# Pre-LN layer with a mixture of experts: sorting the tokens by expert in DRAM instead of running all experts on all tokens

**Profiler page.** One profiled execution on the slowest core, in us unless ns is written; L12 is line 12 of the kernel. 1 busy time (PEld: TensorE's weight loads), 2 busy tenths in 40 slices (PEclk: granted clock), 3 DMA queues, 4 the chain that ended last, 5 costly groups with the idle time before them and its releaser, 6 DMA issues.

```text
span 1828.0 us, 30504 instructions
## 1 busy us (share of the span) xinstructions
PE 1789.1 (98%) x10433; PEld 1579.0 (86%) x10433; DVE 1206.7 (66%) x2463; ACT 930.3 (51%) x1486; POOL 505.0 (28%) x876
## 2 busy tenths in 40 slices
PE   5989999999999999999999999999899999999998
PEld 4779888898988889898888989888789999999998
DVE  6676766767576676757667575764766676766664
ACT  5544545545454554545455454544554545454553
POOL 1341422324132232413233141321323131323220
PEclk9999999999999999999999999999999999999999
DMA  5000000000000000000000000002010101001010
GB/s 170 2 12 12 11 11 11 23 0 23 11 11 21 2 23 0 23 11 11 23 0 23 0 23 11 11 12 76 24 35 24 46 23 38 31 23 46 23 35 24
DMA packets 29585, 43.12 MB, mean 24 GB/s; under 512 B 1495, under 2 KB 24622, under 8 KB 29550
## 3 DMA queue, kind: packets, MB, share of 16 engines
q1 hardware_dynamic: 29454, 42.41, 7.0%
q0 software_dynamic: 96, 0.26, 0.2%
HBM read 25.89 MB, written 16.78 MB: 23 GB/s over the span
## 4 chain that ended last, share of the span: by engine, by line
PE 93%; DVE 3%; POOL 1%; ACT 1%; issue 1%; DMA 1%; SPq 0%; DVEq 0%; ACTq 0%; POOLq 0%
PE bank L222 90%; PE bank L1178 2%; PE bank L1310 1%; PE bank L1246 1%; DMA h_w_f<-in_L_attn_h_w_dram 1%; POOL lnw L425 1%; DVE stats L740 0%; PE bank L1329 0%; ACT h_w_hi L521 0%; DVE G_lo L721 0%; DVE work L745 0%; DVE h L1119 0%; POOL work L469 0%; ACT G L536 0%; ACT fm_w_hi L521 0%
## 5 line engine op out<-in xcount | busy, mean ns | idle before, releaser
L531 ACT ACTIVATE G_hi<-bank,cols 128x512 fp32r<-128x512 f32 x384 | 265.1, 690 | 521.2 <-PE bank L222 521.1
L721 DVE TENSOR_TENSOR G_lo<-G,G_hi 128x512 fp32r<-128x512 f32 x384 | 335.0, 876 | 272.4 <-ACT G L536 272.4
L536 ACT ACTIVATE G<-bank,cols 128x512 f32<-128x512 f32 x384 | 262.5, 683 | 5.9 <-DVE G_lo L721 5.9
L415 POOL TENSOR_TENSOR lnw<-stats 128x4 f32<-128x4 f32 x76 | 17.9, 235 | 802.4 <-DVE stats L740 762.0
L222 PE MATMUL bank<-nT_hi,h_w_lo 128*128 128x512 f32 x512 | 205.2, 401 | 4.1 <-DVE nT_lo L721 1.9
L222 PE MATMUL bank<-G_hi,h_w_lo 128*128 128x512 f32 x512 | 200.1, 391 | 1.9 <-DVE G_lo L721 1.9
L222 PE MATMUL bank<-nT_lo,h_w_hi 128*128 128x512 f32 x512 | 201.8, 394 | 0.0
L222 PE MATMUL bank<-nT_hi,h_w_hi 128*128 128x512 f32 x512 | 201.1, 393 | 0.0
L222 PE MATMUL bank<-G_lo,h_w_hi 128*128 128x512 f32 x512 | 199.7, 390 | 0.0
L222 PE MATMUL bank<-G_hi,h_w_hi 128*128 128x512 f32 x512 | 199.6, 390 | 0.0
L702 ACT CAST H_hi<-h 128x512 fp32r<-128x512 f32 x128 | 79.4, 620 | 192.6 <-DVE h L1119 151.3
(11 more groups left out here) (190 smaller groups left out, 4500.5 us busy)
## 6 DMA issues: line engine op xcount, KB each, us to landing
xin<-in_L_attn_x_dram SPq DMA_DIRECT2D x16, 512.0 KB, 3.5
x_between_phases<-resid SPq DMA_DIRECT2D x16, 512.0 KB, 2.7
x<-x_between_phases SPq DMA_DIRECT2D x16, 512.0 KB, 4.4
out_dram<-y SPq DMA_DIRECT2D x16, 512.0 KB, 3.2
h_w_f<-in_L_attn_h_w_dram SPq DMA_DIRECT2D x4, 1024.0 KB, 11.2
fm_w_f<-in_L_attn_fm_w_dram SPq DMA_DIRECT2D x2, 1024.0 KB, 13.2
e<-in_L_ffn_rW_dram SPq DMA_DIRECT2D x2, 512.0 KB
e<-in_L_ffn_rW_dram SPq DMA_DIRECT2D x1, 1024.0 KB
```

Of the source, the lines that this page charges most:

```text
L415: g.tensor_tensor(w[2], me, mo, ALU.add).then_inc(done, 1)
L531: a.activation(G[0][:, slot, :], upB[u % 2][:, :], ACT.Gelu, bias=col(B1[j], ht))
L536: a.activation(G32[:, u % 2, :], upB[u % 2][:, :], ACT.Gelu, bias=col(B1[j], ht)).then_inc(s["gelu_done"], 1)
L721: return v.tensor_tensor(dst, src, hi.bitcast(F32), ALU.subtract)
```

**Timings so far.**

| | us |
|---|---|
| median of 3 executions (1828.22 to 1831.39) | 1828.56 |
| the profiled execution's own time | 1828.0 (its span) |
| TensorE (PE) busy | 1789.1 (98%) |
| VectorE (DVE) busy | 1206.7 (66%) |
| ScalarE (ACT) busy | 930.3 (51%) |
| GpSimd (POOL) busy | 505.0 (28%) |
| share of PE in the chain that ended last | 93% |
| bytes moved by DMA | 43.12 MB, mean 24 GB/s |

**Reference program.**

```python
x = L0_attn_x                                   # (4, 2048, 256)
def attn(x):
    n  = ln(x)
    W1 = gelu(n @ h1_w1 + h1_b1) @ h1_w2 + h1_b2   # inner width 1024
    W2 = gelu(n @ h2_w1 + h2_b1) @ h2_w2 + h2_b2
    t  = tril(W1 @ W2.T) @ n
    x1 = x + ln(gelu(t))
    return x + gelu(ln(x1) @ fm_w1 + fm_b1) @ fm_w2 + fm_b2
x = x + attn(layernorm(x))

def ffn(X):                                     # E = 8 experts, K = 2, inner width 128
    shared = silu(X @ sW1 + sb1) @ sW2 + sb2
    act = sqrt(softplus(X @ routing_W.T + expert_bias))
    top_vals, top_idx = top_k(act, 2)
    combine = sum(one_hot(top_idx, 8) * top_vals[..., None], axis=-2)
    hdn = silu(einsum('nd,edh->enh', X, rW1) + rb1)
    y = einsum('enh,ehd->end', hdn, rW2) + rb2
    return shared + einsum('ne,end->nd', combine, y)
out = x + ffn(layernorm(x))
```

**Change tried.** The routing of a block (normalisation of x2, logits, top 2, and a running count of tokens per expert by a prefix matmul) moves into the attention stage, three blocks behind. GpSimd writes each token's normalised row twice, by indirect DMAs of 128 rows, into DRAM regions, one for each expert and each half of the tokens. Before that, ACT issues eight DMAs that fill all of both region tensors (tokens and outputs, each of 73,728 rows of 1 KB) with zeros, in the middle of block 0; GpSimd's first scatter waits for the first four. The expert stage runs 80 tiles of 256 rows, at most the number of tiles that the regions can need: each tile loads its rows, picks its expert's weights by an index read from SBUF into a register, and stores its outputs to DRAM. A third stage computes the combine weights, runs the shared expert over the 16 blocks, gathers each token's two expert outputs by indirect DMAs of GpSimd (8 for each block), and adds them up on DVE.

```diff
+SLOTS = 256
+GROUP_BLOCKS = 8
...
+    TOP = 2
+    GROUPS = NBLK // GROUP_BLOCKS
...
+    REGION_TILES = GROUP_BLOCKS * TOKENS_PER_BLOCK // SLOTS
+    REGIONS = GROUPS * UNITS
+    TILES_A_GROUP = TOP * REGION_TILES + EXPERTS
+    NT = GROUPS * TILES_A_GROUP
...
+    xs_rows = nc.dram_tensor("tokens_by_expert", (REGIONS * REGION_TILES * SLOTS, D), F32, kind="Internal").ap()
+    ys_rows = nc.dram_tensor("outputs_by_expert", (REGIONS * REGION_TILES * SLOTS, D), F32, kind="Internal").ap()
+    xs_tiles = xs_rows.rearrange("(r p s) d -> p r s d", p=P, s=2)
+    ys_tiles = ys_rows.rearrange("(r p s) d -> p r s d", p=P, s=2)
...
+                def load_xs(tau):
+                    q = tau % 4
+                    if tau >= 4:
+                        sp.wait_ge(b["bT_ps"], tau - 3)
+                    if tau == 0:
+                        sp.wait_ge(b["tables_ready"], 1)
+                    if tau == TILES_A_GROUP:
+                        sp.wait_ge(b["tables_ready"], 2)
+                        sp.wait_ge(r["scattered"], 16 * TOP * TILES * NBLK)
+                    offset_of[tau] = sp.value_load(offs_i[0:1, tau:tau + 1], min_val=0,
+                                                   max_val=REGIONS * REGION_TILES - 1)
+                    sp.dma_start(xs_ring[q][:, :, :],
+                                 xs_tiles[:, bass.ds(offset_of[tau], 1), :, :].rearrange("p r s d -> p (r s) d"))\
+                      .then_inc(b[f"xs_loaded{q}"], 16)
+                def store_y(tau):
+                    q = tau % 4
+                    sp.wait_ge(b["y_formed"], tau + 1)
+                    sp.dma_start(ys_tiles[:, bass.ds(offset_of.pop(tau), 1), :, :].rearrange("p r s d -> p (r s) d"),
+                                 y_ring[:, q, :, :]).then_inc(b[f"y_stored{q}"], 16)
...
+                def scatter(j, first, last):
+                    if first == 0:
+                        pool.wait_ge(r["r_idx"], j + 1)
+                        g.tensor_tensor(ptouch[:, 4:8], C_HALF, C_HALF, ALU.add)
+                    for n in range(first, last):
+                        g.indirect_dma_start(xs_rows[:, :], bass.IndirectOffsetOnAxis(ap=idx_cur[:, n:n + 1], axis=0),
+                                             xr_of(j)[:, n % TILES, :], None).then_inc(r["scattered"], 16)
...
+                def iteration(i, routes, scatters):
+                    norm_t_b(i - 1)
+                    norm_t_c(i - 1)
+                    norm_n_a(i + 1)
+                    if scatters:
+                        scatter(i - 3, 0, TILES)
+                    norm_n_b(i + 1)
+                    if scatters:
+                        scatter(i - 3, TILES, 2 * TILES)
+                    norm_n_c(i + 1)
+                    if routes:
+                        r_norm_a(i - 2)
+                    norm_t_a(i)
+                    if routes:
+                        r_norm_b(i - 2)
...
+                pool.wait_ge(r["padded"], 16 * 2 * GROUPS)
+                with pool.Fori(3, NBLK - 1) as i:
+                    iteration(i, True, True)
...
+                def w1_lo_in(tau, e):
+                    if tau >= 3:
+                        pool.wait_ge(b["b_up"], tau - 2)
+                    g.tensor_copy(w1buf[:, tau % 3, D:2 * D],
+                                  tab[:, bass.ds(e, 1), D:2 * D].rearrange("p o n -> p (o n)")).then_inc(b["w1_lo"], 1)
+                def w2_in(tau, e):
+                    if tau >= 3:
+                        pool.wait_ge(b["b_down"], tau - 2)
+                    g.tensor_copy(w2buf[:, tau % 3, :],
+                                  tab[:, bass.ds(e, 1), 2 * D:4 * D].rearrange("p o n -> p (o n)")).then_inc(b["w2_in"], 1)
...
+                for q in range(4):
+                    pool.wait_ge(b[f"y_stored{q}"], 16 * (NT // 4))
+                def gather(blk):
+                    q = blk % 2
+                    if blk >= 2:
+                        pool.wait_ge(c_["c_acc"], 10 * (blk - 1))
+                    for n in range(TOP * TILES):
+                        g.indirect_dma_start(g_in[q][:, n, :], None, ys_rows[:, :],
+                                             bass.IndirectOffsetOnAxis(ap=idx_all[:, blk, n:n + 1], axis=0))\
+                         .then_inc(c_[f"gathered{q}"], 16)
+                pool.wait_ge(s["down_done"], unit_base(NBLK) + NH)
+                for blk in range(NBLK):
+                    gather(blk)
...
+                next_units(0, None)
                 hi_weights(("h1", 1))
                 hi_weights(("h1", 2))
+                act.wait_ge(s["const_pool"], 3)
+                for first in range(0, REGIONS * REGION_TILES, REGION_TILES * UNITS // 2):
+                    rows = REGION_TILES * UNITS // 2
+                    act.dma_start(xs_tiles[:, first:first + rows, :, :].rearrange("p r s d -> p r (s d)"),
+                                  state[:, 0, :].unsqueeze(1).to_broadcast([P, rows, 2 * D])).then_inc(r["padded"], 16)
+                for first in range(0, REGIONS * REGION_TILES, REGION_TILES * UNITS // 2):
+                    act.dma_start(ys_tiles[:, first:first + rows, :, :].rearrange("p r s d -> p r (s d)"),
+                                  state[:, 0, :].unsqueeze(1).to_broadcast([P, rows, 2 * D])).then_inc(b["y_padded"], 16)
                 h_part(0)
...
+                def w1_hi_in(tau):
+                    expert_of(tau)
+                    if tau >= 3:
+                        act.wait_ge(b["b_up"], tau - 2)
+                    a.copy(w1buf[:, tau % 3, 0:D],
+                           tab[:, bass.ds(expert[tau], 1), 0:D].rearrange("p o n -> p (o n)")).then_inc(b["w1_hi"], 1)
+                def XT_hi(tau):
+                    act.wait_ge(b["bT_ps"], tau + 1)
+                    if tau >= 2:
+                        act.wait_ge(b["b_up"], tau - 1)
+                    a.copy(XTt[tau % 2][0][:, :, :], M[tau % 2][:, :].rearrange("p (k n) -> p k n", k=KD))\
+                     .then_inc(b["bX_hi"], 1)
+                def hidden(tau):
+                    bias = cols[:, bass.ds(expert.pop(tau) + ROW["rb1"], 1)]
+                    act.wait_ge(b["b_up"], tau + 1)
+                    if tau >= 3:
+                        act.wait_ge(b["b_down"], tau - 2)
+                    a.activation(H[0][:, tau % 3, :], upB[tau % 2][:, 0:SLOTS], ACT.Silu, bias=bias)\
+                     .then_inc(b["b_hi"], 1)
+                    if tau >= 2:
+                        act.wait_ge(b["b_lo"], tau - 1)
+                    a.activation(s32[:, tau % 2, :], upB[tau % 2][:, 0:SLOTS], ACT.Silu, bias=bias)\
+                     .then_inc(b["b_s32"], 1)
...
+                a.activation(cfw[:, 1, :], cfw[:, 0, :], ACT.Exp, scale=-1.0).then_inc(c_["cf_exp"], 1)
...
+                def route(j):
+                    lg = rank_banks(j)[0][:, 0:TILES * 2 * EXPERTS].rearrange("p (t e) -> p t e", t=TILES)
+                    n = r["r_route"]
+                    dve.wait_ge(r["r_logits"], j + 1)
...
+                    mx.then_inc(n, 1)
+                    dve.wait_ge(n, 6 * j + 3)
+                    v.tensor_copy(lgv_all[:, one(j), :].rearrange("p o (k t) -> p (o k) t", t=TILES),
+                                  top8[:, :, 0:TOP].rearrange("p t k -> p k t")).then_inc(r["r_kept"], 1)
...
+                    v.tensor_tensor(picked[:, :, :], oh[:, 0, :, :], oh[:, 1, :, :], ALU.add).then_inc(r["r_picked"], 1)
...
+                def positions(j):
+                    ranks = rank_banks(j)[1][:, 0:TILES * EXPERTS].rearrange("p (t e) -> p t e", t=TILES)
+                    totals = rank_banks(j)[1][:, TILES * EXPERTS:2 * TILES * EXPERTS].rearrange("p (t e) -> p t e", t=TILES)
+                    cur = curs[:, one(group_of(j)), :].rearrange("p o e -> p (o e)")
+                    n = r["r_pos"]
+                    dve.wait_ge(r["r_prefix"], j + 1)
+                    if not (isinstance(j, int) and j == 0):
+                        dve.wait_ge(n, 8 * j)
+                    v.tensor_copy(base8[:, 0, :], cur).then_inc(n, 1)
+                    for t in range(1, TILES):
+                        dve.wait_ge(n, 8 * j + t)
+                        v.tensor_tensor(base8[:, t, :], totals[:, t - 1, :], base8[:, t - 1, :], ALU.add).then_inc(n, 1)
+                    dve.wait_ge(n, 8 * j + TILES)
+                    v.tensor_tensor(cur, totals[:, TILES - 1, :], base8[:, TILES - 1, :], ALU.add).then_inc(n, 1)
+                    v.tensor_tensor(pos[:, :, :], ranks, base8[:, :, :], ALU.add).then_inc(n, 1)
+                    dve.wait_ge(n, 8 * j + 6)
+                    v.tensor_tensor(prod[:, :, :, :], oh[:, :, :, :],
+                                    pos[:, :, :].unsqueeze(1).to_broadcast([P, TOP, TILES, EXPERTS]),
+                                    ALU.mult).then_inc(n, 1)
+                    dve.wait_ge(n, 8 * j + 7)
+                    v.tensor_reduce(idxf[:, :], prod[:, :, :, :].rearrange("p k t e -> p (k t) e"), AXIS_X,
```

(202 more changed lines are left out.)

1046 lines of the change are left out of this document (574 added, 472 removed).

**Effect.** The edit cost 49.9% of the run time.

The change made the kernel take half as long again: the median of the new kernel is 2741.01 us (2729.13 to 2748.19) against 1828.39 us, a ratio of 1.499 (95% interval 1.4949 to 1.5031), so 913 us more. The profiled execution of the new kernel has a span of 2746.5 us.

The account below looks back on a forecast made before the run. Before the change TensorE was taken to bound the expert stage; its 508 us would become about 430 with the new stages, giving 1750 us. Adding 440 us of zeroing gave 2190 us, 8 times in 10 between 1990 and 2380.

Parts of the forecast that it names:

- ScalarE held by the zeroing: Block 0 of the attention stage: ACT sits in the issues of 151 MB of zeroing, some 440 us, TensorE waiting for GELUs.
- the tiles of the expert stage: Expert stage: DVE and ACT operations with register loads take some 2.3 us a tile, 185 us for 80.
- the last stage: Last stage: GpSimd's eight indirect DMAs per block, taken as 10 us against about 7 us on DVE, 160 us in all.
- the routing in the attention stage: Attention stage: the routing inside it, mostly on TensorE, costs 60 us.
- without the zeroing in the way: Whole kernel: if the queue takes the eight large DMAs without holding ACT, about 1750 us; faster given 0.18.

**Why the prediction was wrong.**

The forecast was slower, 2190 us with a range of 1990 to 2380; measured were 2741 us. The direction was right, and so was the mechanism that was to cause it, ScalarE held by the zeroing; but that is about a third of what was lost. Three other terms of the sum were far too small: the tiles of the expert stage, the last stage, and the routing in the attention stage. The forecast also said that without the zeroing in the way the kernel would take about 1750 us, less than before; with the zeroing taken off ScalarE, and only that, it took 2438.8 us. So the direction would have held without the cause that was forecast, and that the number is not further off is luck: the zeroing was sized 109 us too high.

The main cause, outright: of the 913 us, 331 were ScalarE standing in the issues of the zeroing DMAs, 326 were the expert tiles running one DMA load at a time because SP's stores stood ahead of its loads, 108 were the same fault in the last stage, and 94 were the normalisation for the routing on GpSimd. The 331 is the wait in the profile (issuing the zeroing from SP in early pieces gained 302); the other three are what a run with that one thing mended gained. With all four mended the kernel takes 1918.0 us, 1.0493 times the kernel before. Of the 89 us that remain, some 20 are still a stall behind a piece of the zeroing; the rest belongs to the design as it stands with these edits, and no run shows how low it could go.

- **The zeroing holds ScalarE: right, sized too high.** Forecast were 440 us of standing, from 151 MB at 315 GB/s; TensorE waited 331.3 us. The engines moved 386 GB/s, and the last two of the eight DMAs were still under way when ScalarE was free, since an issue stands only until the DMA before it is nearly through (the second returned at 71.8 us, and the first had landed by 79.9). The Trainium skill, "Perfetto Trace Analysis", section "DMA Instruction — HWDGE (DVE, Sync)", says that the sequencer is held until all descriptors of a DMA are generated, and that the engines may start before that when more are generated than the buffer holds. The trace agrees in part: the issues behind a DMA in flight lasted 42 to 48.8 us, up to one transfer of 18.9 MB, but the first returned in 0.44 us with all of its own 18.9 MB still to be moved. Issued by SP in 15 pieces at places where SP had more time, the same bytes cost about 29 us instead of 331.
- **A tile of the expert stage, 2.3 us: wrong, and the largest miss.** It was the sum of one engine's operations, about right for what an engine does in a tile (with the stores moved back DVE was busy for about 2.1 us a tile, and a tile took 2.83 us). Not asked was how far ahead the loads can run. SP issues in order: load of tile t+4, store of tile t, load of tile t+5. DVE forms the output of tile t only after it has split tile t+4. So a load waited for the one before it to be loaded, transposed, split and answered by a store: 6.85 us a tile, 549 us for the 80 (1850.2 to 2399.0) where 185 were forecast. With the stores moved two tiles back and nothing else touched, the kernel took 2415.0 us. The four buffers were there all along; the order of one queue let only one load be under way.
- **The last stage, 160 us by GpSimd's gathers: wrong.** The eight gathers cost about what was taken for them (0.95 us each and 0.30 us between them, 10 us a block), but the block took 22 us, 333.5 us in all, since SP's load of the normalised rows stood behind a load that waited for the store of an earlier block (5.9 us of load, with 3.0 us of store landing ahead of it, in the chain of one block). With that load moved ahead the block took 13.7 us and the kernel 2633.1 us, and then DVE and TensorE took turns; the gathers did not set it in either: ahead of them GpSimd waited for DVE, 157.7 us before and 51.6 us after the load was moved.
- **Routing in the attention stage, 60 us: three times too small.** It cost 179 us, 14.5 us a block over the last twelve blocks. The work on TensorE was priced, and the wait for the helper ahead of it was not: GpSimd's normalisation took 8.3 us a block on an engine whose next results TensorE waits for. On DVE the same four operations took 1.6 us and the kernel 2647.2 us. Of the 7.5 us a block left then, 4.6 are added work on TensorE (84.0 us busy a block, 79.4 before; 55 us over twelve blocks, so this part was priced about right), and 2.0 a wait for GpSimd's operations of the attention layer; why those come later than before was not tested, but GpSimd's scatters lie in the same blocks.

The misses are -109 us for the zeroing, +364 for the tiles, +174 for the last stage and +119 for the routing, in sum 548 of the 551 us between 2741 and 2190 (the terms are read from the profiled execution, which took 7 us longer than the median).

And why the idea itself gains so little: even with all four mended, from an early operation of the last block in the attention stage to the end it takes 608 us instead of 640. TensorE is busy for 432 us of it where it was busy for 628, so the work saved is there, but most of it turns into waiting: a tile now passes through TensorE, ScalarE and DVE, with 512 KB of DMA (212 GB/s in that stage), and the shared expert and the gathers come after. Which of these sets the 2.83 us of a tile was not taken apart. Against the 32 us won there stand the blocks of the attention stage: that operation comes 118 us later than before.

**What to carry to other kernels.**

Before pricing a pipelined stage by the busiest engine, walk once round each queue that works in order: if a load stands behind a store, and that store's data can only be formed after a later load, the ring has the depth that the order allows, not the number of its buffers (here one load under way in a ring of four, 6.85 us a tile instead of 2.83). A large DMA holds the engine that issues the next one, so issue it from an engine with time to spare, in pieces no longer than its slack, and look at which issue comes next. And when work moves under a stage that is already bound by TensorE, price the slowest helper ahead of TensorE's next instruction, not only the columns that are added.

**What the runs showed of the hardware.**

- An issue does not stand for its own transfer but for an earlier one: ScalarE's first DMA of 18.9 MB was issued in 0.44 us and the seven after it in 42 to 48.8 us each, and SP's DMAs of 25 MB in 0.43 to 1.35 us, while the small load behind one of them stood for 45.8 us.
- TensorE's granted clock was 0.50 (1.2 GHz) while it stood in the zeroing, and 0.65 on average in the stage where it was busy for half the time; there the transposes of a tile took 421 ns each (median), and 273 ns when the loop was broken and the clock back at 0.98.
- GpSimd took 2.08 us for a subtract and multiply by per-partition values on 128x256, 5.1 times DVE's 0.41 us, though its 128x512 copies of weights took only 0.63 us. The price is not fixed: over the whole kernel the operation took 1.21 to 2.81 us, and 1.22 us for the eight between 1839 and 1934 us; what made the others slower was not tested.
